# Graph attention on one core: the low passes of a row's last mirrored tile, and their addition, at another place in the step

## The diff under test

A unit is marked `late` when it has a mirrored tile, the unit behind it has none, and the unit behind that is turned by TensorE and split. That holds for units 1, 4, 8, 13 and 19: the tiles (1, 0), (2, 1), (3, 2), (4, 3) and (5, 4). For a late unit low_X leaves the end of step g + 2 and stands in step g + 3, right behind the cosines; add_X leaves the start of VectorE's step g + 3 and stands at that step's end. The order in which additions are counted follows. All else stays.

```diff
+            t.late = False
...
+        for last, diagonal, first in zip(units, units[1:], units[2:]):
+            last.late = last.pair and not diagonal.pair and first.turned and first.split
...
         for g in range(STEPS):
             p2, p3 = unit(g - 2), unit(g - 3)
-            if p3 is not None and p3.pair:
+            if p3 is not None and p3.pair and not p3.late:
                 p3.addX = adds
                 last_add[p3.k] = adds
                 adds += 1
             if p2 is not None and p2.closes and p2.g < UNITS - 1:
                 p2.addD = adds
                 last_add[p2.a] = adds
+                adds += 1
+            if p3 is not None and p3.late:
+                p3.addX = adds
+                last_add[p3.k] = adds
                 adds += 1
...
# VectorE, each step
-                if p3 is not None and p3.pair and g < UNITS:
+                if p3 is not None and p3.pair and not p3.late and g < UNITS:
                     add_X(p3)
...
                     if g == 0 and h == 0:
                         sums_of_squares(4)
+                if p3 is not None and p3.late:
+                    add_X(p3)
...
# TensorE, each step
-                t, p1, p2 = unit(g), unit(g - 1), unit(g - 2)
+                t, p1, p2, p3 = unit(g), unit(g - 1), unit(g - 2), unit(g - 3)
                 if t is not None:
                     cosines(t)
+                if p3 is not None and p3.late:
+                    low_X(p3)
...
-                if p2 is not None and p2.pair and not soon:
+                if p2 is not None and p2.pair and not soon and not p2.late:
                     low_X(p2)
```

## The computation

```python
y = norm(x, axis=-1, keepdims=True)          # x: 4096 x 128
A = x @ x.T / (y @ y.T)                      # cosines, symmetric
A = tanh(A * b / 8.0) * 8.0
A = exp(A) * adj                             # adj: 4096 x 4096 of 0 and 1, not symmetric
A = A / sum(A, axis=-1, keepdims=True)
return layernorm(x + (A @ x) @ W.T + bias)
```

## Baseline

| what | value |
|---|---|
| time, median of 3 runs | 339.4 us (339.25 to 339.42) |
| the profiled execution's own time | 339.54 us |
| its span | 337.8 us |
| TensorE matmul (PE) busy | 319.7 us, 95% |
| GpSimd (POOL) busy | 278.7 us, 83% |
| ScalarE (ACT) busy | 255.1 us, 76% |
| VectorE (DVE) busy | 246.6 us, 73% |
| granted clock of TensorE | 1.0 |
| chain that ended last | PE 64%, ACT 11%, POOL 10%, DVE 9%, issue 5% |
| GpSimd busy in 40 slices, tenths | 2821179979899999999999999999998978879745 |

### One profiled run, no edit

How to read it: one execution, slowest core, us unless ns; L and a number is a source line. 1 busy time by engine, 2 the same in 40 slices (tenths; PEclk the granted TensorE clock), 3 DMA queues, 4 the chain that set the end, 5 groups by cost and what they waited for, 6 DMA issues and landing times.

```text
span 337.8 us, 4815 instructions
## 1 busy us (share of the span) xinstructions
PE 319.7 (95%) x1652; PEld 171.1 (51%) x1652; DVE 246.6 (73%) x362; ACT 255.1 (76%) x424; POOL 278.7 (83%) x200
## 2 busy tenths in 40 slices
PE   6689999999999999999999999989999999999994
PEld 6445544545555445554555444444545455464564
DVE  3998876579657776479768388695768678787776
ACT  5857968658885978678968759786959669778595
POOL 2821179979899999999999999999998978879745
PEclk9999999999999999999999999999999999999999
DMA  7999863996398399976589897879989987914006
GB/s 210 408 390 422 352 257 66 332 376 252 69 338 340 62 245 362 287 322 266 162 246 367 201 404 263 188 277 277 370 243 340 293 329 227 310 33 93 2 2 248
DMA packets 63480, 86.43 MB, mean 256 GB/s; under 512 B 51552, under 2 KB 52320, under 8 KB 55264
## 3 DMA queue, kind: packets, MB, share of 16 engines
q1 hardware_dynamic: 63312, 86.06, 76.2%
q10 hardware_dynamic: 144, 0.07, 0.1%
HBM read 71.43 MB, written 2.10 MB: 218 GB/s over the span
## 4 chain that ended last, share of the span: by engine, by line
PE 64%; ACT 11%; POOL 10%; DVE 9%; issue 5%; POOLq 0%; DVEq 0%
PE S L911 17%; PE accX L988 6%; PE accX L999 6%; PE accX L989 6%; PE accD L970 6%; PE accD L962 5%; PE accD L964 5%; PE TZ L935 5%; POOL DL L425 4%; ACT S L513 4%; POOL XSL L406 3%; DVE M L769 3%; ACT S L515 2%; PE accD L948 2%; ACT XH L522 2%
## 5 line engine op out<-in xcount | busy, mean ns | idle before, releaser
L425 POOL TENSOR_TENSOR DL<-M,DH 128x1024 f16<-128x1024 f32 x64 | 136.4, 2131 | 5.9 <-ACT DH L537 2.7
L513 ACT ACTIVATE S<-S,scale 128x1024 f32<-128x1024 f32 x72 | 78.4, 1089 | 53.9 <-PE S L911 53.9
L760 DVE SCALAR_TENSOR_TENSOR M<-S,M 128x1024 f32<-128x1024 f32 x56 | 68.4, 1221 | 51.6 <-ACT S L515 51.5
L769 DVE SCALAR_TENSOR_TENSOR M<-S,M 128x1024 f32<-128x1024 f32 x72 | 87.6, 1216 | 15.6 <-ACT S L515 15.5
L515 ACT ACTIVATE S<-S 128x1024 f32<-128x1024 f32 x72 | 72.6, 1008 | 2.3
L418 POOL CAST DH<-M 128x1024 f16<-128x1024 f32 x52 | 53.9, 1037 | 23.0 <-DVE M L769 20.6
L911 PE MATMUL S<-xhi 128*128 128x512 f16 x144 | 54.7, 380 | 6.3 <-DVE M L769 4.6
L406 POOL TENSOR_TENSOR XSL<-M,XSH 128x1024 f16<-128x1024 f32 x24 | 51.2, 2135 | 5.1 <-ACT XSH L530 5.1
L911 PE MATMUL S<-xhi,xlo 128*128 128x512 f16 x144 | 54.6, 379 | 0.0
L911 PE MATMUL S<-xlo,xhi 128*128 128x512 f16 x144 | 54.6, 379 | 0.0
L962 PE MATMUL accD<-DH,vH 128*128 128x512 f16 x128 | 48.5, 379 | 1.4 <-POOL DH L418 1.4
(11 more groups left out here) (122 smaller groups left out, 351.5 us busy)
## 6 DMA issues: line engine op xcount, KB each, us to landing
M<-in_adj SPq DMA_DIRECT2D x64, 1024.0 KB, 7.2
xrow<-in_x SPq DMA_DIRECT2D x8, 256.0 KB, 4.7
xT<-in_xt SPq DMA_DIRECT2D x8, 256.0 KB, 7.6
out<-xrow SPq DMA_DIRECT2D x7, 256.0 KB, 2.1
XH<-XSH SPq DMA_TRANSPOSE x12, 4.3
XL<-XSL SPq DMA_TRANSPOSE x12, 4.3
out<-xrow SPq DMA_DIRECT2D x3, 64.0 KB, 1.9
wrow<-in_wt SPq DMA_DIRECT2D x1, 64.0 KB, 3.2
```

Source lines behind the costliest of these rows:

```text
L425: nc.gpsimd.tensor_tensor(DL[t.d % 2][:, part, :], M[slot(t.tileD)][:, part, :], DH[t.d % 2][:, part, :], ALU.subtract).then_inc(s_LD, 1)
L513: nc.scalar.activation(half, half, ACT.Tanh, scale=scale[:, :]).then_inc(s_tanh, 1)
L760: nc.vector.scalar_tensor_tensor(tile, S[:, part, :], PSCALE, tile, ALU.mult, ALU.mult) \
L769: nc.vector.scalar_tensor_tensor(tile, S[:, part, :], PSCALE, tile, ALU.mult, ALU.mult) \
```

## Expected

TensorE was taken to bound the stretch, with only its waits to win: 1.6 us after units 4 and 13 plus 1.2 us after 1, 8 and 19 make 2.8, taken as 2.2: 337.2 us, 8 in 10 between 336.2 and 339.0.

## On the chip

About level: a run takes 0.32% less time than it did.

The changed kernel takes 338.36 us (337.66 to 338.55), the kernel before 339.44 us in the same comparison: ratio 0.9968, interval 0.9958 to 0.9977, or 1.1 us less.

What follows compares the result with a forecast made beforehand.

Steps and rivals of the forecast that it cites:

- What bounds, and that the passes lie on the chain: TensorE, 95% busy, bounds the stretch; only its waits can be won; the chain runs through four low passes, 0.86 us.
- Everything that ScalarE and VectorE derive from the cosines begins 0.86 us earlier: With the late units' low passes behind the cosines, work derived from these starts 0.86 us earlier; transposes start as before.
- 0.8 us each after units 4 and 13: Nothing turned by queue there; TensorE's waits of 0.45 us for XL and 0.31 us for the masked tile shrink: 1.6 us.
- 0.4 us each after units 1, 8 and 19: Next unit queued; second XH moves from about 108.1 to 107.7 us, GpSimd follows through 0.50 us idle: 1.2 us in all.
- The late addition holds the next high passes about 0.5 us in three steps, mostly hidden behind GpSimd: After units 1, 8, 19 high passes wait for the 0.68 us addition, about 0.5 us, mostly within waits for GpSimd.
- GpSimd may not follow all of it, 0.6 us taken off: GpSimd, at 90% or more from 92 to 253 us, may not follow all: 2.2 us taken instead of 2.8.
- The way to a slower kernel: High passes held 0.5 us in three steps, masked tiles 0.6 us in two, GpSimd giving nothing: about 340.3 us; slower 0.06.

## Looking back

### Why the prediction had the sign right and the size at twice the measured one

The forecast was 337.2 us, 2.2 us less than before; measured were 1.1 us less (338.36 against 339.44 us, ratio 0.9968, interval 0.9958 to 0.9977). The main cause of what was measured: moving four low passes (0.86 us) behind the cosines let ScalarE begin the first half's tanh and exp earlier by as much (0.88 us after unit 4), but the passes then stood ahead of the transposes, which ScalarE needs for XH between the first exp and the second tanh. It waited there in all five steps, 0.59 us in the one after unit 4, and so the second half gained only a part. With the passes one place further back, behind the first transposes, the kernel took 336.32 us (ratio 0.9914, interval 0.9899 to 0.9929), and that wait was gone.

- *What bounds, and that the passes lie on the chain:* right. TensorE stayed 95% busy, and only waits were won.
- *"Everything that ScalarE and VectorE derive from the cosines begins 0.86 us earlier":* this is the step that failed. It holds for the first half alone. The prediction itself said that the transposes would start when they did, but didn't follow that through ScalarE's stream, where XH stands ahead of the second tanh. The Trainium skill, "PSUM — Partial Sum Buffer", section "Engine vs sequencer instructions", says that "ScalarE/VectorE/GpSimdE queues are strict FIFO"; this case's trace agrees: after unit 4 the second half's cosines had all been started by 70.52 us, but the tanh came at 73.27 us, behind an XH that waited until 72.30 us.
- *0.8 us each after units 4 and 13:* measured 0.62 us after unit 4. Both places were priced from the two waits of TensorE after unit 4, 0.45 us for XL and 0.31 us for the masked tile; after unit 13 the first of them read 0.19 us in the kernel before, for GpSimd's DL. The gain after unit 13 was 0.17 us, since GpSimd had a gap of only 0.16 us ahead of the next queued tile's low part. With part of GpSimd's work left out of both kernels, unit 13 passed on 0.44 us, and the kernel took 336.06 us against 337.44 us without the change. The change for these two units alone took 338.57 us (ratio 0.9975, 0.9966 to 0.9984).
- *0.4 us each after units 1, 8 and 19:* measured 0.01, 0.17 and 0.16 us; the change for these three alone took 339.13 us (ratio 0.9990, 0.9980 to 1.0001), not clear of noise. The term was taken from when the second of the two XH could start; the first one bound instead, as it waits for the first transposes, and both follow each other without a gap. After unit 8, XH started 0.95 us behind the start of these transposes before and 0.70 us behind it after, so no more than 0.25 us was to be had there.
- *The late addition holds the next high passes about 0.5 us in three steps, mostly hidden behind GpSimd:* right in kind. It held them 0.37 us each time, and with the addition alone moved the time was 339.43 us (ratio 1.0002): hidden within the noise. The way to a slower kernel, by these waits and by VectorE's next masked tiles 0.6 us late in two steps, did not come about. Its 340.3 us is not the sum of its terms either, as three times 0.5 and twice 0.6 us make 2.7 us and not 0.9.
- *GpSimd may not follow all of it, 0.6 us taken off:* right in kind, and it bit at unit 13 with about 0.3 us in the change. The size of 0.6 us was not worked out from rows. GpSimd bites harder where the passes are placed better: with them behind the first transposes TensorE waited 0.43 us for GpSimd's DH after unit 13, and that unit still gave 0.17 us and unit 19 0.34 us, about the 0.16 and 0.32 us that GpSimd had as gaps there, while units 1, 4 and 8 gave 0.86, 0.87 and 0.75 us.
- *The range* (336.2 to 339.0 us) held the time, in its upper part.

Only traces stand behind two readings, as no run tried them apart: that unit 13 gave 0.44 us and not 0.62 with GpSimd relieved because the cosines ahead of its passes had come so early that their second half waited 0.22 us for VectorE, and that GpSimd's gap held unit 19 with the passes behind the transposes. What the late addition costs in that placement stays open: TensorE no longer waits for GpSimd's DL after units 1 and 8 there, which had covered it.

### What to carry to other kernels

When work is moved out of the way of one consumer, ask whom it stands in front of now, and follow the chain through every in-order stream to its end: an engine that takes two inputs in turn gains only as much as the later of the two (here ScalarE's exp came 0.88 us earlier, and its next tanh 0.18 us). Passes that nothing waits for at once are best put behind everything that another engine is about to wait for, here behind the transposes and not only behind the cosines: 336.32 against 338.36 us. Where a gain has to pass through a nearly full engine, look for the gaps that this engine has left: after unit 13 GpSimd had 0.16 us, and 0.17 us came through.

### What the runs showed of the hardware that was not expected

The 24 products that open the program (first row of TensorE's timeline) took 4.82 to 5.49 us from one profiled execution to the next, although the same work stands ahead of them in all; the granted clock of that stretch reads 1.00 in all eight. What follows does not simply shift with them: in four of the eight they took 5.49 us, and the second half of unit 1's cosines started between 19.05 and 19.55 us there; in the kernel before, with 5.20 us, it started at 19.34 us, and the earliest start of all was 18.92 us. So the opening alone moves single traces against each other by up to 0.6 us, and differences of half a microsecond between them are read from a point behind it.
